# Edge stream: the bias of the expert outputs as one product of three bf16 rows instead of two fp32 rows

### What is the reference?

```python
for ei in range(NUM_EXPERTS):
    g = jnp.where(topk_i == ei, w, 0.0).sum(-1)
    hh = jax.nn.gelu(x @ W1[ei] + b1[ei], approximate=False)
    out = out + g[..., None] * (hh @ W2[ei] + b2[ei])
```

### What was edited?

VectorE splits `b2` once, ahead of `s_first`, into three bf16 rows whose sum is the fp32 row, by a helper that is already in the kernel. The rows and a block of bf16 ones lie in two tiles that are free during this stage (`mean`, `rstd`). In each chunk one product of three bf16 rows over 512 columns takes the place of two fp32 products of one row over 256 columns.

```diff
+        b2_rows, ones = mem["mean"][:].bitcast(BF16), mem["rstd"][:].bitcast(BF16)[:, 0:P]
...
                         pause(pe, s_y, c + 1, s_spent)
-                        for t in range(ET):
-                            pe.matmul(p_y[:, t, :], C("ones_row")[0:1], W("e_b2")[0:1], start=(t == 0), stop=False, skip_group_check=True)
+                        pe.matmul(p_y[:], ones[0:3], repeat(b2_rows[0:3], ET), start=True, stop=False, skip_group_check=True)
                         output(c, 0)
...
             ch.step(v.memset(hot[:, 0, :, 0, :], 0.0))
+            ch.step(v.memset(ones, 1.0))
             ch.settle()
+
+            def do(ins):
+                ch.step(ins)
+                ch.settle()
+
+            part, rest, kept = prod[:, 0].rearrange("p h f -> p (h f)"), prod[:, 1].rearrange("p h f -> p (h f)"), msg[:, 0:16].rearrange("p c f -> p (c f)")
+            exact_rows(do, v, b2_rows, W("e_b2"), part, rest, kept, C)
             dve.sem_inc(s_first, 1)
```

### What does the profiler show before the change?

One profiled execution on the slowest core, in us unless ns is written; L12 is line 12 of the kernel. 1 busy time (PEld: TensorE's weight loads), 2 busy tenths in 40 slices (PEclk: granted clock), 3 DMA queues, 4 the chain that ended last, 5 costly groups with the idle time before them and its releaser, 6 DMA issues. The chain is left out here.

```text
span 3705.8 us, 65279 instructions
## 1 busy us (share of the span) xinstructions
PE 2822.8 (76%) x21085; PEld 2385.8 (64%) x21085; DVE 2908.4 (78%) x5994; ACT 2240.0 (60%) x3840; POOL 2348.3 (63%) x2290
## 2 busy tenths in 40 slices
PE   3665666665999999999999999999999700077748
PEld 2554544544888888888888888888888600044436
DVE  9777667774888888888888888888888857777764
ACT  3445445446877877778777777877778212245523
POOL 7887556404777777777777777777777657333311
PEclk8556666656999999999999999999999855566659
DMA  2111011002222222222222222222222123100001
GB/s 72 23 24 25 16 18 18 13 15 47 49 48 48 52 51 48 48 48 54 45 51 48 48 48 48 48 48 48 48 48 48 22 80 91 33 0 0 0 0 45
DMA packets 157458, 144.92 MB, mean 39 GB/s; under 512 B 71192, under 2 KB 133032, under 8 KB 156728
## 3 DMA queue, kind: packets, MB, share of 16 engines
q1 hardware_dynamic: 88608, 109.56, 8.8%
q0 software_dynamic: 68768, 34.45, 8.6%
HBM read 93.03 MB, written 50.82 MB: 39 GB/s over the span
## 5 line engine op out<-in xcount | busy, mean ns | idle before, releaser
L861 POOL DMA_INDIRECT es_got<-node_table,late x1632 | 1578.8, 967 | 497.6 <-issue 497.6
L941 PE MATMUL es_pgot<-hash_space,es_pick 128*128 128x256 bf16 x13056 | 1513.5, 277 | 16.4 <-ACT es_pick L879 16.4
L941 PEld LDWEIGHTS es_pgot<-hash_space,es_pick 128*128 128x128 bf16 x13056 | 1301.8, 100 | 184.0 <-issue 16.8
L875 ACT ACTIVATE es_pick<-es_away,consts 128x512 bf16<-128x512 f32 x1088 | 680.4, 712 | 7.0 <-DMA es_away<-sorted_keys 6.6
L345 POOL DMA_INDIRECT fr_ring<-in_emb,fr_rows x384 | 484.9, 1263 | 217.3 <-issue 112.5
L879 ACT ACTIVATE es_pick<-es_pick,consts 128x4096 bf16<-128x4096 bf16 x136 | 503.8, 3705 | 0.9
L1043 DVE TENSOR_TENSOR es_hot<-es_iota,late 128x1024 bf16<-128x1024 f32 x272 | 331.8, 1220 | 26.6 <-DVE es_st L1083 25.7
L1044 DVE TENSOR_TENSOR es_hot<-es_iota,late 128x1024 bf16<-128x1024 f32 x272 | 330.5, 1215 | 0.0
L1025 DVE TENSOR_REDUCE es_got<-es_prod 128x32 f32<-128x512 f32 x272 | 277.3, 1019 | 39.6
L1023 DVE TENSOR_TENSOR es_prod<-es_pgot,es_own 128x512 f32<-128x512 f32 x272 | 187.4, 689 | 123.2 <-PE es_pgot L941 86.3
L907 ACT ACT_TABLE_LOAD x64 | 82.1, 1283 | 306.0 <-PE ex_phid L948 306.0
(11 more groups left out here) (345 smaller groups left out, 4722.1 us busy)
## 6 DMA issues: line engine op xcount, KB each, us to landing
es_away<-sorted_keys SPq DMA_DIRECT2D x68, 512.0 KB
es_got<-node_table,late POOLq DMA_INDIRECT x1632
edge_states<-es_st SPq DMA_DIRECT2D x68, 384.0 KB, 2.4
expert_outputs<-ex_y SPq DMA_DIRECT2D x64, 256.0 KB
gt_y<-expert_outputs SPq DMA_DIRECT2D x8, 2048.0 KB, 8.6
fr_ring<-in_emb,fr_rows POOLq DMA_INDIRECT x384, 2.5
out_dram<-h SPq DMA_DIRECT2D x1, 4096.0 KB, 16.0
weights<-in_weights SPq DMA_DIRECT2D x1, 2110.0 KB, 13.7
```

What stands on the lines that cost most here:

```text
L861: pool.indirect_dma_start(out=got[:, r, k, :], out_offset=None, in_=table_dram, in_offset=bass.IndirectOffsetOnAxis(ap=src[:, n, k:k + 1]. ...
L875: a.activation(pick[:, r, half, k], away[:, r, half * 4 * P:half * 4 * P + 4 * P], ACT.Square, bias=C("away")[:, k:k + 1]).then_inc(s_act, 1)
L941: mm = pe.matmul(p_got[:, q, c * 256:c * 256 + 256], pick[:, r, q // 2, k, at * P:at * P + P], parts[:, part, k], start=(k == 0 and part = ...
```

### How long did it take before?

| what | value |
|---|---|
| time, median of 3 runs | 3709.23 us (3708.2 to 3709.39) |
| time of the profiled execution | 3707.56 us |
| its span | 3705.8 us |
| PE busy | 2822.8 us (76%) |
| DVE busy | 2908.4 us (78%) |
| ACT busy | 2240.0 us (60%) |
| POOL busy | 2348.3 us (63%) |
| POOL, gathers of the edge stream (L861) | 1632, 1578.8 us busy (967 ns each), 497.6 us idle before them |
| PE, picks of the edge stream (L941) | 13056, 1513.5 us busy |
| granted TensorE clock, 1400 to 2600 us | 0.94 to 0.95 of full speed |

### What was predicted before the run?

The prediction took GpSimd's rate of issuing gathers to bound the stage. From 3709.2 us it took 0 for TensorE's hidden saving and added 2 for the one hold of GpSimd: 3711 us, range 3702 to 3718.

### Faster or slower?

The edit hardly moved the run time (+0.15%).

The changed kernel takes 3714.48 us (median of 35 runs, 3708.72 to 3718.41) against 3709.82 us for the kernel before (35 runs, 3701.98 to 3714.44). The ratio is 1.0015, with a 95% interval of 1.0009 to 1.0020: 0.15% slower, 3.3 to 7.4 us, inside the 0.2% that was forecast as no change. The profiled execution took 3712.45 us, with a span of 3710.6 us. Single executions scatter by several us, so the medians and the stage itself are read here, not one span against another.

What follows compares the result with a forecast made beforehand.

Steps and rivals of the forecast that it cites:

- forecast as no change: Whole kernel: time within 0.2% of the kernel before, chance 0.81.
- the gathers bound the stage: GpSimd's issue of 1632 gathers sets the stage's length, 30.5 us for each of 68 chunks; GpSimd never waits for anybody.
- TensorE's saving would turn into waits: Bias product in each chunk: 0.8 us less, 52 us over 64 chunks, all becoming longer waits of TensorE for VectorE.
- The way to faster that was named: TensorE sets the turn after all: up to 52 us come off, 3657 us; faster by over 0.2% had chance 0.12.
- a late start holds GpSimd once: Stage start: the split delays TensorE and chunk 0 by 5 us, holding GpSimd at the 49th gather about 2.5 us, once.
- the term of about 2.5 us for the hold: 49th gather: chunk 0's buffer freed at 938.8, GpSimd there at 936.2, so held about 2.5 us.
- GpSimd's arrival at the 49th gather: Stage start: GpSimd reaches the gather that reuses chunk 0's buffer at 936.2 us, as in the kernel before.
- The slower case that was named: Every chunk: shifted VectorE stretches one more gather by 0.4 us, giving 3737 us; slower by over 0.2% had chance 0.07.

### Why was the prediction right, and where it was off?

**The main cause.** The split of the bias into three bf16 rows stands ahead of the signal that lets TensorE begin the stage. It takes VectorE 5.5 us. Through TensorE's first picks it delays chunk 0 on VectorE, whose gather buffer is freed late, and GpSimd, which issues 1632 gathers in a row and sets the length of the stage, stands still once for 5.6 us; before any other gather it is 0.3 us. The kernel became 4.7 us slower by the medians (3709.8 to 3714.5 us). With the split moved into an idle time of VectorE behind the signal, and the new product kept, the stall was gone and the kernel took 3707.5 us, beside 3708.8 us before (ratio 1.000, 0.9991 to 1.0009). With five splits ahead of the signal and the old products, GpSimd stood still for 24.8 us and the kernel took 3728.1 us, beside 3708.5 us.

**That the gathers bound the stage: right.** It was read from a row in which every gather starts 0.3 us after the last, with no longer gap. With 20 gathers a chunk in place of 24, the rows of the other four columns left out, the old kernel took 3640.9 us beside 3709.1 us. In five traces with 24 gathers (the split made once, twice, five times, or moved behind the signal) the stage was 3.1 to 21.2 us longer than before, and the gathers' busy and idle time moved with it to 0.1 us.

**That TensorE's saving would turn into waits: right, with a size of 0.77 us a chunk against 0.8 estimated.** TensorE is busy 49.4 us less, and between 1000 and 2800 us it waits 37 us more for VectorE (71.3 to 108.2 us). The way to faster that was named, that TensorE sets the turn after all and 3657 us come out, was wrong in a stronger way than was argued: even with 20 gathers a chunk the new product changed the turn, the time from one chunk to the next, from 29.47 to 29.42 us only. VectorE comes next: it waited for TensorE there no more than 31.4 us in 1700 us.

**That a late start holds GpSimd once: right in kind, half in size.** The step that was off is the term of about 2.5 us for the hold, of which the sum took 2; the wait measured 5.6 us, 5.3 us without the 0.3 us that stand before every gather. The 2.8 us between them, with times counted from VectorE's first copy of the stage:

- The split was put at 5 us and took 5.46 us to TensorE's first product (0.68 to 6.14 us).
- The delay grew on the way: VectorE's message products, after which it frees the buffer, started at 59.4 us before (932.87 - 873.45) and at 66.1 us after (941.16 - 875.08), 6.7 us later. Of the 1.2 us gained, 0.5 us are in TensorE's first 240 picks (28.11 and 28.65 us) and 0.4 us comes from a wait of VectorE for its own result behind the last pick. The prediction took the delay to stay as it was. Much of this may be chance of the one trace: over the kernels with 24 gathers the same picks took 27.8 us (two splits) to 28.7 us (one split alone).
- GpSimd's arrival at the 49th gather was taken from the kernel before, where gathers beside VectorE's scans had been stretched (one took 1.63 us). In the changed kernel the scans came after the arrival, and by the even pace GpSimd was there 0.8 us sooner (62.0 us after VectorE's first copy, 937.07 - 875.08, against 62.8 us, 936.22 - 873.45).
- From the end of VectorE's reading (942.04 us) to the start of the gather that it released (942.37 us) 0.3 us passed, which the prediction left out.

The sum, 3711 us, was therefore some 3 us short of the measured 3714.5 us, inside the range of 3702 to 3718 us. That the parts were put too low did not matter for the forecast of no change, since even the whole loss is 0.15%, inside 0.2%, though its interval reaches that bound. The slower case that was named, gathers stretched in every chunk by a shifted VectorE (3737 us; 68 times 0.4 us would give 3736.4 us), did not come: they took 967 ns each in both kernels.

**What stays open.** With one split alone and the old products the stall was in the trace (5.2 us) and the stage 5.5 us longer, but the times (3709.1 beside 3708.8 us, ratio 0.9991 to 1.0009, so at most 3.3 us more) did not show it. Scatter may be part of it: over six traces the gathers' own time ranged over 6.4 us and the rest of the program from 1605.4 to 1608.5 us. But the interval leaves out the 5.2 us, and with five splits and the old products 19.5 us of a stall of 24.8 us arrived, where its interval (13.7 to 26.3 us) takes in the whole. That the old products take back some of a late start is therefore not excluded for a single split; no run settled it.

### What carries over to other kernels?

Before work is taken off an engine, find the queue that never waits, and check who comes next behind it: here GpSimd's gathers needed 30.5 us a chunk, VectorE 29.4 us (measured with fewer gathers), and of 0.75 us saved on TensorE next to nothing reached either. Setup work ahead of a stage's start signal can cost time although it is done once: here it took 5.5 us, and the queue that bounds the stage had 2.5 us of slack on its first reused buffer. Put such work into an idle time behind the signal. A slack read from a trace should be taken with the pace that the bounding engine would have without the other's work beside it.

### What did the hardware show that was not expected?

Gathers are longer beside some of VectorE's work. Between 1000 and 2800 us of the kernel before 156 of 1415 gathers took over 1.0 us, where the usual one took 0.95 us, and the longest 1.50 us. Of the 177 gathers that ran beside the 16 scans of a chunk (L1083), 146 were such long ones. Of the 98 that ran beside the message products (L1079), 49 were long, but 47 of these ran into the scans as well: beside the products alone 2 of 50 were long (0 of 35 in the changed kernel), beside the scans alone 99 of 129 (100 of 127). So it is the scans, and not the products of two tensors just ahead of them, that go with the long gathers. GpSimd's and VectorE's timeline of the kernel before at the first such place; VectorE had begun the message products of L1079 at 932.87 us:

```profile
932.93 1.63 POOL L861 DMA_INDIRECT es_got<-node_table,late  x1 [0.31 <-issue]
933.89 3.06 DVE L1083 TENSOR_TENSOR_SCAN es_st<-es_ex,es_st,es_msg 128x32 f32<-128x32 f32 x16
934.87 1.04 POOL L861 DMA_INDIRECT es_got<-node_table,late  x1 [0.30 <-issue]
```

In all this is 33 us of the gathers' time in that stretch (what the 1415 gathers took over 0.945 us each). The Trainium skill (SBUF — State Buffer, "Who interferes with whom") lays such stalls of GpSimd's DMAs to copies, casts and scalar operations of VectorE, and says that products of two tensors were not seen to stall a DMA. For the products the trace agrees (2 of 50); the scans are not among the operations that it names. It also says that a VectorE instruction with two inputs in SBUF contends with a GpSimd instruction that reads SBUF. Scans and products both have two such inputs here, so that fits the scans (99 of 129) and not the products. No run here varied the scans by themselves, so what in them holds a gather up stays open.
